# The softmax shift's branch: unrolled bodies behind the end of TensorE's and VectorE's programs

## The edit

On both engines the branch becomes an explicit `br_eq` on the loaded flag. The block for a flag of 1 follows at once and raises the semaphores; the body for a flag of 0 is emitted behind the end of the engine's program, once per shift, and branches back. The last block of each program now branches over these bodies to the end. On TensorE the waits for placed queries and keys, for the two shared banks A and B and for the 68 of `maxima_read` move into the body for a flag of 0; the first scores of the next step now wait for the placed keys and queries.

```diff
+                        steps = shift_steps(layer)
+                        forked = nc.cur_bb
+                        dve.br_eq(small, 0, on_true=f"dve_slow{i}", on_false=f"dve_fast{i}")
+                        nc.switch_bb(f"dve_fast{i}", parent=forked)
+                        dve.sem_inc(sems["maxima_read"], 68)
+                        dve.sem_inc(sems["dve_step"], steps)
+                        dve.br(f"dve_go{i}")
+                        nc.switch_bb(f"dve_go{i}", parent=forked)
+                        shifts.append((i, layer, done[0], forked))
+                        done[0] += steps
...
+                    last = nc.cur_bb
+                    dve.br("dve_end")
+                    for i, layer, steps, forked in shifts:
+                        nc.switch_bb(f"dve_slow{i}", parent=forked)
+                        slow_shift(i, layer, steps)
+                        dve.br(f"dve_go{i}")
+                    nc.switch_bb("dve_end", parent=last)
...
                     def scores(i, layer, j):
                         g, kb = divmod(j, NT)
+                        if j == 0:
+                            pe.wait_ge(sems["keys_placed"], at("keys_placed", i - 1, 16))
+                            pe.wait_ge(sems["queries_placed"], at("queries_placed", i - 1, 16))
...
                     def shift(i, layer):
 
-                        pe.wait_ge(sems["queries_placed"], at("queries_placed", i, 16))
-                        pe.wait_ge(sems["keys_placed"], at("keys_placed", i, 16))
                         if layer:
                             pe.wait_ge(sems["gain_flag_made"], 1)
                         else:
                             pe.wait_ge(sems["flag_made"], at("flag_made", i))
-
+                        small = pe.value_load(flag[0:1, layer:layer + 1], min_val=0, max_val=1)
+                        forked = nc.cur_bb
+                        pe.br_eq(small, 0, on_true=f"pe_slow{i}", on_false=f"pe_fast{i}")
+                        nc.switch_bb(f"pe_fast{i}", parent=forked)
+                        pe.sem_inc(sems["maxima_full"], 68)
+                        pe.br(f"pe_go{i}")
+                        nc.switch_bb(f"pe_go{i}", parent=forked)
+                        shifts.append((i, layer, forked))
+
+                    def slow_shift(i, layer):
+
+                        pe.wait_ge(sems["queries_placed"], at("queries_placed", i, 16))
+                        pe.wait_ge(sems["keys_placed"], at("keys_placed", i, 16))
                         before = order[:order.index((i, ("a_shift", 0)))]
                         pe.wait_ge(a_read, sum("A" in USES.get(w[0], "") for _, w in before))
                         pe.wait_ge(b_read, sum("B" in USES.get(w[0], "") for _, w in before))
-                        small = pe.value_load(flag[0:1, layer:layer + 1], min_val=0, max_val=1)
...
-                        with pe.Else():
-                            pe.sem_inc(sems["maxima_full"], 68)
+
                         pe.wait_ge(sems["maxima_read"], at("maxima_read", i, 68))
...
+                    last = nc.cur_bb
+                    pe.br("pe_end")
+                    for i, layer, forked in shifts:
+                        nc.switch_bb(f"pe_slow{i}", parent=forked)
+                        slow_shift(i, layer)
+                        pe.br(f"pe_go{i}")
+                    nc.switch_bb("pe_end", parent=last)
```

More of the change, by code:

```diff
@@ L597, in _ @@
                     pending = []
+                    shifts = []
                     def rstd(of):
@@ L741, in shift @@
                         small = dve.value_load(flag[0:1, layer:layer + 1], min_val=0, max_val=1)
[L742 to L768, removed]
@@ L769, in shift @@
-                        with dve.Else():
-                            dve.sem_inc(sems["maxima_read"], 68)
-                            dve.sem_inc(sems["dve_step"], done[0] - before)
+                        steps = shift_steps(layer)
[3 more added lines that the diff above has]
+                        dve.sem_inc(sems["maxima_read"], 68)
@@ new lines, in shift, with shift_steps, slow_shift @@
+                        dve.sem_inc(sems["dve_step"], steps)
[3 more added lines that the diff above has]
+                        done[0] += steps
+                    def shift_steps(layer):
+                        return 1 + GROUPS * GH * (2 * NT - 1 if layer else 0)
+                    def slow_shift(i, layer, steps):
+                        done[0] = steps
+                        link(V.memset(negm[:], 0.0))
+                        n = 0
+                        for g in range(GROUPS):
+                            for hh in range(GH):
+                                for b in range(NT):
+                                    n += 1
+                                    dve.wait_ge(sems["maxima_full"], at("maxima_full", i, n))
+                                    w = (b + 1) * P if layer else SEQ
+                                    src = ps[:, AB + n % 2, 0:w]
+                                    if layer:
+                                        if n > 1:
+                                            dve.wait_ge(sems["maxima_read"], at("maxima_read", i, n - 1))
+                                        if b:
+                                            step(V.tensor_copy(smax[:, 0:b * P], ps[:, AB + n % 2, 0:b * P]))
+                                        link(V.tensor_tensor(smax[:, b * P:w], ps[:, AB + n % 2, b * P:w], causal[:],
+                                                             ALU.add))
+                                        src = smax[:, 0:w]
+                                    c = 32 * hh + PAD * HD
+                                    V.tensor_reduce(negm[:, g, b, c:c + 1], src, AX, ALU.max, negate=True)\
+                                        .then_inc(sems["maxima_read"], 1)
+                        own = part(i, "prepare")
+                        for g in range(GROUPS):
+                            dve.wait_ge(sems["maxima_full"], at("maxima_full", i, 65 + g))
+                            V.tensor_tensor(q_st[:, own, g, :], q_st[:, own, g, :], ps[:, AB + g % 2, :], ALU.add)\
+                                .then_inc(sems["maxima_read"], 1)
+                        assert done[0] == steps + shift_steps(layer)
@@ L1118, in shift @@
                         pe.wait_ge(b_read, sum("B" in USES.get(w[0], "") for _, w in before))
-                        small = pe.value_load(flag[0:1, layer:layer + 1], min_val=0, max_val=1)
                         own = part(i, "prepare")
[L1121 to L1135, removed]
-                                for b in range(NT):
-                                    last = mm(ps[:, AB + g % 2, b * P:(b + 1) * P], negm[:, g, b, :], ident16[:],
-                                              start=True, stop=True)
-                                last.then_inc(sems["maxima_full"], 1)
@@ L1140, in shift @@
-                        with pe.Else():
-                            pe.sem_inc(sems["maxima_full"], 68)
+                        n = 0
+                        for g in range(GROUPS):
+                            for hh in range(GH):
+                                for b in range(NT):
+                                    n += 1
+                                    if n > 2:
+                                        pe.wait_ge(sems["maxima_read"], at("maxima_read", i, n - 2))
+                                    w = (b + 1) * P if layer else SEQ
+                                    head = slice(32 * hh, 32 * hh + 32)
+                                    mm(ps[:, AB + n % 2, 0:w], q_st[head, own, g, b * P:(b + 1) * P],
+                                       k_st[head, own, g, 0:w], start=True, stop=True)\
+                                        .then_inc(sems["maxima_full"], 1)
@@ L1142, in shift @@
+                        for g in range(GROUPS):
+                            pe.wait_ge(sems["maxima_read"], at("maxima_read", i, 64 + max(0, g - 1)))
+                            for b in range(NT):
+                                last = mm(ps[:, AB + g % 2, b * P:(b + 1) * P], negm[:, g, b, :], ident16[:],
+                                          start=True, stop=True)
+                            last.then_inc(sems["maxima_full"], 1)
                         pe.wait_ge(sems["maxima_read"], at("maxima_read", i, 68))
```

## What the kernel has to compute

```python
x = x + _L0_attn_ref(_layernorm(x))
x = x + _L0_ffn_ref(_layernorm(x))      # 8 experts, top 2
x = x + _L1_attn_ref(_layernorm(x))     # causal
x = x + _L1_ffn_ref(_layernorm(x))      # 6 experts, top 2
...
attn = jnp.einsum('bhqd,bhkd->bhqk', query, key) / scale
attn = jax.nn.softmax(attn, axis=-1)
```

## The kernel as it stood

| | before |
|---|---|
| time, median of 3 runs (lowest to highest) | 1058.74 us (1058.17 to 1060.27) |
| the profiled execution: its own time / its span | 1057.68 us / 1055.9 us |
| TensorE matmuls busy | 920.8 us (87% of the span) |
| VectorE busy | 697.9 us (66%) |
| ScalarE busy | 572.0 us (54%) |
| mean granted clock of TensorE | 0.958 |
| the queries' load (q_st from q_rows), issue to landing | 3.9 us |
| instruction queues q8 and q14 | 1.03 MB and 0.44 MB |

### Its profile

The page is one execution under the profiler, slowest core; times in us unless marked ns, Lnnn a source line. Parts: engine busy times, 40 slices in busy tenths (PEclk is TensorE's granted clock), DMA queues, the critical chain, the costliest instruction groups (busy, mean ns, idle before and its releaser), DMA issues. The chain is left out here.

```text
span 1055.9 us, 18153 instructions
## 1 busy us (share of the span) xinstructions
PE 920.8 (87%) x6643; PEld 443.6 (42%) x6651; DVE 697.9 (66%) x2088; ACT 572.0 (54%) x833; POOL 159.5 (15%) x132
## 2 busy tenths in 40 slices
PE   6587899899898999988889799898989888999965
PEld 2122234434344343443444445444444445454443
DVE  4665565675756667677368575776768595866576
ACT  2475866565756657666464263463636455554511
POOL 1100002113031120311102103020102011112110
PEclk8699999999999999999999899898989999999988
DMA  6220212211222112220322204022040403122200
GB/s 229 65 67 15 81 81 81 92 45 38 98 73 92 56 57 76 66 92 1 92 80 67 106 1 144 9 64 90 18 135 5 148 1 112 41 72 71 71 1 20
DMA packets 51761, 72.64 MB, mean 69 GB/s; under 512 B 3284, under 2 KB 49148, under 8 KB 49340
## 3 DMA queue, kind: packets, MB, share of 16 engines
q1 hardware_dynamic: 51356, 69.71, 20.3%
q10 hardware_dynamic: 288, 1.45, 0.4%
HBM read 53.90 MB, written 17.26 MB: 67 GB/s over the span
## 5 line engine op out<-in xcount | busy, mean ns | idle before, releaser
L482 ACT ACTIVATE prob<-ps 128x1024 f32<-128x1024 f32 (+3 forms) x512 | 423.8, 863 | 231.2 <-PE ps L1047 116.6
L1061 PE MATMUL ps<-prob,vals 128*32 128x512 f32 (+3 forms) x2048 | 240.0, 537 | 7.3 <-DVE o_sb L777 2.9
L1043 PE MATMUL ps<-q_st,k_st 32*128 32x512 f16 (+3 forms) x1024 | 149.4, 356 | 26.1 <-ACT prob L482 18.3
L877 DVE SCALAR_TENSOR_TENSOR work<-work,ps 128x512 f32<-128x512 f32 x136 | 93.4, 687 | 99.2 <-ACT work L537 98.5
L1198 PEld LDWEIGHTS ps<-down,work 128*128 128x128 f32 x1088 | 142.4, 196 | 23.4 <-DVEq L770 5.4
L537 ACT ACTIVATE work<-ps 128x512 f32<-128x512 f32 x136 | 81.4, 598 | 129.8 <-PE ps L1177 127.9
L1198 PE MATMUL ps<-down,work 128*128 128x128 f32 x1088 | 145.9, 281 | 5.5 <-DVEq L770 4.9
L450 POOL TENSOR_TENSOR work<-work 128x512 f32<-128x512 f32 x56 | 74.0, 1323 | 329.2 <-DVE work L883 311.0
L1175 PE MATMUL ps<-f_hi,up_hi 128*128 128x512 f16 x272 | 105.0, 386 | 17.1 <-DVE x_mix L808 6.7
L1043 PEld LDWEIGHTS ps<-q_st,k_st 32*128 32x128 f16 x1024 | 40.8, 91 | 184.2 <-ACT prob L482 101.9
L450 POOL TENSOR_TENSOR work<-work,gate_cols 128x512 f32<-128x512 f32 x50 | 65.5, 1311 | 277.2 <-DVE work L883 277.2
(11 more groups left out here) (178 smaller groups left out, 935.9 us busy)
## 6 DMA issues: line engine op xcount, KB each, us to landing
k_st<-k_rows SPq DMA_DIRECT2D x16, 512.0 KB, 3.9
q_st<-q_rows SPq DMA_DIRECT2D x16, 512.0 KB, 3.9
work<-g_rows SPq DMA_DIRECT2D x4, 2048.0 KB, 7.5
gate_cols<-g_rows SPq DMA_DIRECT2D x4, 2048.0 KB, 7.5
work<-g_rows SPq DMA_DIRECT2D x4, 1536.0 KB, 6.6
gate_cols<-g_rows SPq DMA_DIRECT2D x3, 1536.0 KB, 6.4
k_rows<-khi SPq DMA_DIRECT2D x32, 128.0 KB, 2.4
q_rows<-qhi SPq DMA_DIRECT2D x32, 128.0 KB, 3.5
```

The costliest lines, as they stand in the source:

```text
L482: A(prob[:, j % 3, 2 * half:2 * half + 2, q0:SEQ], ps[:, 2 * half:2 * half + 2, q0:SEQ], ACT.Exp, scale=SCORE_SCALE[layer]).then_inc(sems[ ...
L877: V.scalar_tensor_tensor(u[:, k % 2, :], th[:, k % 2, :], 1.0, ps[:, AB, :], ALU.add, ALU.mult).then_inc(a_read, 1)
L1043: last = mm(ps[:, hh, q0:SEQ], k_st[head, own, g, kb * P:(kb + 1) * P], q_st[head, own, g, q0:SEQ], start=True, stop=not layer)
L1061: last = mm(ps[32 * hh:32 * hh + 32, OB, q0:SEQ], vh, prob[:, j % 3, hh, q0:SEQ], start=kb == 0, stop=kb == NT - 1)
```

## A guess before measuring

The prediction took TensorE to bound the kernel (matmuls busy 87% of the span), idling for VectorE at shifts. It summed 15 + 1 - 2 = 14 us off 1058.7, said 1045 us, 8 times in 10 between 1035 and 1054.

## Timing with the edit

New time over old: 0.967, so faster.

The kernel after the change takes 1024.22 us (median of 4 runs, 1022.44 to 1024.76), the kernel before, run beside it, 1058.45 us (1058.15 to 1060.27). The ratio is 0.967, with a 95% interval of 0.9653 to 0.9687: about 34 us, or 3.3%, faster.

What follows compares the result with a forecast made beforehand.

Steps and rivals of the forecast that it cites:

- the mechanism of the stall: At a shift, VectorE's increment released TensorE 3.05 us after VectorE's last work, read as flag load and jump over the long unrolled body.
- the sum had 14: Whole kernel: 15 us of waits gone, plus 1 in the first shift, less 2 taken off, gives 14 us saved.
- 15 less the 2 taken off: TensorE's waits at shifts: 15 of 23.0 us go, less 2 us for the end jump and recovered time meeting other limits.
- The wait of 23.0 us on VectorE's increment: In 8 of 16 shifts matmuls are released by VectorE's increment, 23.0 us of TensorE idle time; the change removes this wait.
- The estimate that TensorE's own branch leaves 1 us a shift, 8 us in all: At shifts TensorE still loads the flag and branches itself, perhaps 1 us each, so about 8 of 23.0 us remain.
- The clock: TensorE: shorter pauses may also spare it some clock; no size given.
- Several shifts of layer 0 give nothing: In layer 0 several shifts end with the gate itself, as the 0.96 us before 195.83, and give nothing.
- 1 us for the first: First shift: TensorE waits 6.81 us, mostly for the queries' load; flag load and branch now run under it, some 1 us.
- Two us taken off for the jump at the end and for recovered time that meets other limits: Program-end jump of 1 to 3 us, mostly beside the last store, and recovered time meeting exponentials or gates: 2 us off.

## Looking back

### Why the prediction was wrong

The prediction said 1045 us (1035 to 1054) and faster with a chance of 0.89; the kernel took 1024.22 us. The direction and the mechanism of the stall held. The size was off by more than a factor of two: the spans differ by 33.4 us where the sum had 14. Of the 19.4 us between them, 9.0 are matmul time at a higher clock, which the sum did not hold; 5.1 are idle time of layer 1 (18.1 us gone, where 15 less the 2 taken off had been counted); 2.3 are layer 0 (3.3 instead of 1); and 3.0 lie at the start and are not the change's.

**Main cause, as measured.** VectorE stalled at the branch over the unrolled body of layer 1, 2.7 to 4.8 us in seven shifts, 22.0 us in all, where the fall-through costs 0.04 us. TensorE needs VectorE right there, so the stall became its idle time, and after each such hole it ran at half clock for 3.4 to 6.8 us. With VectorE's bodies alone moved, and TensorE as before in everything, the kernel took 1030.0 us against 1059.4; with 180 memsets added to VectorE's body of layer 0, which never runs, 1089.1 us.

**The wait of 23.0 us on VectorE's increment: right.** It was read as the jump over the long body rather than as work, and the jump it was. The Trainium skill, "Runtime: NRT & Kernel Launch", section "Instruction fetch mechanics", says that a taken branch to a target outside the pages that the sequencer holds makes it fetch the target page by DMA before it goes on. The traces agree. In the hole from 716.0 to 719.3 us of the kernel before, one packet of each instruction queue is all that the DMA engines moved (queue, kind: packets, MB, share).

```profile
DMA packets 2, 0.02 MB, mean 7 GB/s; under 512 B 0, under 2 KB 0, under 8 KB 0
## 3 DMA queue, kind: packets, MB, share of 16 engines
q8 instruction: 1, 0.02, 2.8%
q14 instruction: 1, 0.01, 0.6%
```

That the packet of q14 is VectorE's is inferred, but its number follows VectorE's bodies alone: 54 packets in both kernels that hold them inline as before, 65 with the padded bodies, and 36 in the three with VectorE's bodies moved, wherever TensorE's stand. In the three kernels with VectorE's bodies inline, each of the 30 stalls over 2.6 us has a packet of q14 inside and ends 1.25 to 1.52 us behind the end of its first one; none of the 18 short ones, up to 0.50 us, has one. The packet of q8 is missing from six of the seven long stalls in the kernel with VectorE's bodies inline and TensorE's moved, so it is not what VectorE waits for.

**The estimate that TensorE's own branch leaves 1 us a shift, 8 us in all: wrong, the first step that failed.** It was taken as a third of VectorE's 3.05 us. But TensorE's instruction queue ran ahead of its array. After the change the flag was loaded at 697.45 us while weight loads of the expert's matmuls ran from 696.65 to 698.52, and the next gate matmul had no idle time before it. In 15 of the 16 shifts the array has no idle time at its flag load and branch, and in the other the idle time ends with ScalarE's exponentials. So all 23.0 us of waiting for the increment went, not 15.

**The clock: a term named, and not sized; the second step that failed, and the larger one.** The prediction only said that shorter pauses may spare some clock. Around the hole at 716 us of the kernel before, the windows view reads:

```profile
709.00:716.10 7.10, 7.03 (x76) 3.81 (x74) 5.15 (x23) 3.58 (x7) 1.29 (x1) 1.00 0.46 134
716.10:719.20 3.10, 0.00 (x0) 0.00 (x0) 0.09 (x1) 0.00 (x0) 0.00 (x0) 0.95 0.04 8
719.20:726.00 6.80, 6.76 (x40) 4.08 (x41) 3.12 (x14) 3.63 (x5) 0.00 (x0) 0.52 0.50 148
```

A granted clock of 0.52 over 6.80 us is nearly all of it at 1.2 instead of 2.4 GHz; 40 matmuls fill it, where the 7.10 us ahead held 76. Every one of the seven holes has such a stretch of 3.4 to 6.8 us at its end or just behind it. In the stretch of layer 1 the same matmuls took 464.7 us before and 455.7 after: 9.0 us that the sum left out. That is one trace of each kernel: in the three traces with VectorE's stalls this stretch holds 462.9 to 467.5 us of matmul time, in the three without them 449.0 to 457.1, so the sign is safe and the size is not. The term was there to be read: the score matmul just behind that hole took 0.61 us, against 0.39 us elsewhere.

**Several shifts of layer 0 give nothing: right.** The last five of layer 0 follow each other at the same distance before and after, to 0.02 us; the gate ends the wait there, 0.96 us each time. The first three, which stand in differently planned steps, gave 3.1 us between them, where the prediction had 1 us for the first: that shift's wait fell only from 6.81 to 6.15 us, and the rest came as shorter steps behind it. The stretch of layer 0 took 489.9 us before, 489.4 with VectorE's bodies alone moved and 486.1 with TensorE's half of the change alone, so it is that half that gives this, as far as one trace of each shows.

**Two us taken off for the jump at the end and for recovered time that meets other limits: the first cost nothing, the second 4.9 us.** Of the 23.0 us, 18.1 us of idle time are gone in the stretch of layer 1; the rest came back there as other waits of TensorE, for VectorE's x_mix (6.7 us before, 9.1 after) and y_tok (1.9 and 3.3) and ScalarE's exponentials (5.3 and 6.5). The jump at the end cost nothing: the span ends 3.3 us after VectorE's last operation before, 3.2 after, and TensorE's jump took 3.40 us while VectorE still worked. So the sum by spans is 18.1 us of idle time in layer 1, 9.0 of clock there, 3.3 in layer 0 and 3.0 at the start: 33.4 us.

**The 3.0 us at the start are not the change's.** They lie ahead of the first branch, where both kernels do the same. With the change in place and only TensorE's wait put back, the first shift came at 31.6 us and a clock of 0.81, as before the change; with VectorE's bodies inline again it came at 28.3 and 0.93. So it does not follow the change. What it follows, the kernel or the execution, is not shown, since each kernel has one trace.

**What stays open.** The half of the change that frees TensorE from the wait for VectorE's increment is worth 1.2% alone (1046.5 against 1059.4 us), as it lets TensorE work into VectorE's stall. Beside VectorE's half its worth is not resolved: 1030.0 us without and 1024.2 us with it, from different sets of runs with overlapping intervals of the ratio. In the traces its part of the idle time of layer 1 shows (56.4 us without it, 51.8 with it), but the clock of those two executions went the other way (449.0 and 455.7 us of matmul time). Of the stalls over bodies of the same length, the one of 4.83 us is the one whose packet of q14 started only 3.02 us after the branch, against 0.93 to 1.18 us in the others, and the last one, of 0.48 us, has no such packet. Why the packet came late there, and was not needed here, was not tried; since the last one became 2.74 us in the kernel with the padded bodies, the place of the target in the code may matter.

### What to carry to other kernels

A branch over a long unrolled body can be paid on the common path, even if the body never runs, as VectorE's 2.7 us and more here: put rare bodies behind the end of the engine's program, so that the common path falls through. Look for the price not in busy time but in a semaphore increment that comes microseconds after its engine's last work. When a wait of several microseconds on TensorE goes, look for a half-clock stretch behind it and add it to the sum, read from the granted clock around one such hole; and don't charge TensorE for its own flag load and branch where its queue has matmuls left to run.

### What the runs showed of the hardware

- The stall depends on how much code is jumped over: over the body of 69 listed operations 0.16 to 0.50 us on VectorE, over 181 operations 2.7 us or more in seven of eight shifts, over 249 (the padded one) 2.71 to 2.94 us in all eight. The long ones end 1.25 to 1.52 us behind a packet of instruction queue q14; the longest, 4.83 and 5.53 us, are those whose packet started 3.02 and 3.70 us after the branch.
- TensorE jumped over bodies of 80 matmuls at 0.20 to 0.37 us a branch, in both layers; its branch that falls through took 0.06 to 0.09 us. Its one jump over all sixteen bodies, at the end of the program, took 3.29 to 3.40 us. VectorE's branch that falls through took 0.04 to 0.05 us. The Trainium skill, "Advanced Engine Details and Errata", section "Control Flow Timing", gives about 108 ns for a compare-and-branch; the branches that fell through here took less, the taken ones of TensorE more, and the measurement decides.
- Each of the seven holes of 2.52 to 4.91 us that VectorE's stalls left in TensorE's work had a stretch of 3.4 to 6.8 us at half clock at its end or just behind it. With the padded bodies such a stretch came behind seven of the eight new holes of layer 0, and the one at the start, which the first of them falls into, became longer (20.5 us instead of 17.1).
